# Recommender tower: 16-bit whole-number row numbers in the first and the last one-hot unit

## The edit

The row numbers of units 0 and 4 are kept as 16-bit whole numbers, and these units are compared with a column that holds k in every partition, in place of the constant k. Units 1 to 3 stay as they are. The third conversion on ScalarE becomes two instructions, and GpSimd makes the column once at the start.

```diff
+WHOLE_UNITS = (0, len(UNITS) - 1)
+WHOLE_TABLES = [t for u in WHOLE_UNITS for t in UNITS[u]]
...
-        hot_rows = sb("hot_rows", [128, ONE_HOT, SLAB], f16)
+        float_rows = sb("float_rows", [128, ONE_HOT - len(WHOLE_TABLES), SLAB], f16)
+        whole_rows = sb("whole_rows", [128, len(WHOLE_TABLES), SLAB], i16)
+        chunk_number = sb("chunk_number", [128, ROW_CHUNKS], f32)
...
+        def rows_of(u):
+
+            first, n = UNITS[u][0], len(UNITS[u])
+            if u in WHOLE_UNITS:
+                at = WHOLE_TABLES.index(first)
+                return whole_rows[:, at:at + n, :]
+            at = first - len(UNITS[0])
+            return float_rows[:, at:at + n, :]
...
+            nc.gpsimd.iota(chunk_number[:, :], pattern=[[1, ROW_CHUNKS]], base=0, channel_multiplier=0,
+                           allow_small_or_imprecise_dtypes=True).then_inc(chunk_number_made, 1)
...
-                nc.scalar.activation(hot_rows[:, lo:hi, :], hot_ids[:, lo:hi, :], ACT.Identity,
-                                     bias=minus_first_row[:, 0:1]).then_inc(hot_rows_made, 1)
+                runs = {0: [(0, 1)], 1: [(1, 3)], 2: [(3, 4), (4, 5)]}[part]
+                for first, end in runs:
+                    t, stop = UNITS[first][0], UNITS[end - 1][-1] + 1
+                    dst = rows_of(first) if end == first + 1 else float_rows[:, t - len(UNITS[0]):stop - len(UNITS[0]), :]
+                    last = nc.scalar.activation(dst, hot_ids[:, t:stop, :], ACT.Identity, bias=minus_first_row[:, 0:1])
+                last.then_inc(hot_rows_made, 1)
...
-                    nc.vector.tensor_scalar(hot[:, k, 0:n, :], hot_rows[:, first:first + n, :],
-                                            float(k), None, ALU.is_equal).then_inc(hot_made, 1)
+                    number = chunk_number[:, k:k + 1] if u in WHOLE_UNITS else float(k)
+                    nc.vector.tensor_scalar(hot[:, k, 0:n, :], rows_of(u), number, None, ALU.is_equal).then_inc(hot_made, 1)
...
+            dve.wait_ge(chunk_number_made, 1)
             make_hot(FIRST, 0)
```

More of the change, by code:

```diff
@@ L243, in build @@
         minus_first_row_made = sem("minus_first_row_made")
+        chunk_number_made = sem("chunk_number_made")
         ident_zeroed = sem("ident_zeroed")
@@ L562, in make_hot @@
             def make_hot(slab, u):
-                first, n = UNITS[u][0], len(UNITS[u])
+                n = len(UNITS[u])
                 for part, (lo, _) in enumerate(ID_PARTS):
```

## What the kernel has to compute

```python
e = jnp.stack([tbl_0[ids[:, 0]], ..., tbl_25[ids[:, 25]]], axis=1)
combined = jnp.concatenate([dense[:, None, :], e], axis=1)          # 2048 x 27 x 128
interactions = jnp.einsum('bfd,bgd->bfg', combined, combined)
iu, ju = jnp.triu_indices(27, k=1)
z = jnp.concatenate([dense, interactions[:, iu, ju]], axis=1)
h = jnp.concatenate([z, dense], axis=1)
h = jnp.maximum(h @ W_top1 + b_top1, 0.0)
h = jnp.maximum(h @ W_top2 + b_top2, 0.0)
y = h @ W_top3
```

## Baseline

| what | value |
|---|---|
| time, median of 3 | 391.86 us (390.75 to 392.21) |
| profiled execution's own time, span | 392.91 us, 391.1 us |
| TensorE (PE) busy | 356.2 us, 91% |
| GpSimd (POOL) busy | 274.9 us, 70% |
| VectorE (DVE) busy | 194.5 us, 50% |
| ScalarE (ACT) busy | 162.2 us, 41% |
| chain that ended last | POOL gathers L408 60%, issue 19%, PE 7% |
| gathers L408 | 272, 1008 ns each, 82.3 us of "issue" between them |
| comparisons L577 | 320, 109.8 us |

### One profiled run, no edit

One profiled execution on the slowest core, in us unless ns is written; L12 is line 12 of the kernel. 1 busy time (PEld: TensorE's weight loads), 2 busy tenths in 40 slices (PEclk: granted clock), 3 DMA queues, 4 the chain that ended last, 5 costly groups with the idle time before them and its releaser, 6 DMA issues.

```text
span 391.1 us, 8841 instructions
## 1 busy us (share of the span) xinstructions
PE 356.2 (91%) x3125; PEld 349.0 (89%) x3125; DVE 194.5 (50%) x519; ACT 162.2 (41%) x300; POOL 274.9 (70%) x279
## 2 busy tenths in 40 slices
PE   0555989999899999999999999999999999999987
PEld 0555979999799989999899989999899989999987
DVE  1488626774247640775247640775247640772213
ACT  2354474355323735245423725255423725235512
POOL 4787777777777777777777777777777777777000
PEclk9989799999999999999999999999999999999999
DMA  7999242642253322522253322632253222514030
GB/s 190 244 256 274 61 113 59 149 100 57 67 124 98 100 61 70 150 84 71 63 122 100 99 62 71 154 81 69 61 124 84 53 63 71 142 49 84 15 72 3
DMA packets 46283, 38.85 MB, mean 99 GB/s; under 512 B 32766, under 2 KB 39158, under 8 KB 46266
## 3 DMA queue, kind: packets, MB, share of 16 engines
q1 hardware_dynamic: 35390, 18.42, 19.3%
q0 software_dynamic: 8704, 17.84, 18.0%
q10 hardware_dynamic: 2172, 2.37, 2.4%
HBM read 33.06 MB, written 5.55 MB: 99 GB/s over the span
## 4 chain that ended last, share of the span: by engine, by line
POOL 60%; issue 19%; PE 7%; SPq 6%; DMA 6%; ACT 1%; POOLq 0%; ACTq 0%; DVE 0%
POOL rows L408 60%; SPq L292 5%; DMA hot_ids<-ids 3%; PE gram L743 2%; PE lookup L708 2%; DMA pair_products<-stage 1%; DMA rows<-tbl,idx 1%; DMA inter<-pair_products 1%; PE lookup L724 1%; PE mlp L767 0%; PE mlp L768 0%; PE mlp L769 0%; SPq L335 0%; PE lookup L767 0%; PE lookup L857 0%
## 5 line engine op out<-in xcount | busy, mean ns | idle before, releaser
L408 POOL DMA_INDIRECT rows<-tbl,idx x272 | 274.2, 1008 | 86.2 <-issue 82.3
L708 PE MATMUL lookup<-hot,table_high 125*128 125x256 f32 x576 | 147.7, 295 | 17.8 <-DVE table_low L582 13.7
L577 DVE TENSOR_SCALAR hot<-hot_rows 128x512 fp32r<-128x512 f16 (+1 forms) x320 | 109.8, 409 | 107.3 <-PE lookup L708 98.2
L708 PE MATMUL lookup<-hot,table_low 125*128 125x256 f32 x576 | 144.3, 289 | 0.0
L708 PEld LDWEIGHTS lookup<-hot,table_high 125*128 125x128 f32 x576 | 114.1, 198 | 19.5 <-issue 13.6
L708 PEld LDWEIGHTS lookup<-hot,table_low 125*128 125x128 f32 x576 | 114.1, 198 | 0.0
L743 PE MATMUL gram<-emb 128*104 128x104 f32 x1024 | 96.6, 255 | 1.1 <-ACT emb L280 0.6
L743 PEld LDWEIGHTS gram<-emb 128*104 128x104 f32 x1024 | 95.4, 172 | 1.6 <-issue 1.6
L472 ACT COPY stage<-gram 104x416 f32<-104x416 f32 x128 | 64.8, 506 | 31.8 <-PE gram L743 31.6
L280 ACT COPY emb<-lookup 128x512 f32<-128x512 f32 (+1 forms) x40 | 21.8, 544 | 104.6 <-PE lookup L708 101.3
L724 PE MATMUL lookup<-ident,rows 128*128 128x128 f32 x272 | 40.1, 277 | 12.7 <-ACT emb L283 9.3
(11 more groups left out here) (81 smaller groups left out, 277.3 us busy)
## 6 DMA issues: line engine op xcount, KB each, us to landing
pair_products<-stage SPq DMA_DIRECT2D x28, 169.0 KB
rows<-tbl,idx POOLq DMA_INDIRECT x272, 2.6
raw<-tbl SPq DMA_DIRECT2D x5, 448.0 KB
hot_ids<-ids SPq DMA_DIRECT2D x8, 256.0 KB, 3.4
raw<-tbl ACTq DMA_DIRECT2D x4, 448.0 KB
inter<-pair_products SPq DMA_DIRECT2D x15, 117.0 KB
hot_ids<-ids SPq DMA_DIRECT2D x8, 192.0 KB, 3.3
hot_ids<-ids SPq DMA_DIRECT2D x8, 128.0 KB, 3.3
```

Of the source, the lines that this page charges most:

```text
L408: nc.gpsimd.indirect_dma_start(rows[h][:, n * EMBED:(n + 1) * EMBED], None, tables[f], bass.IndirectOffsetOnAxis(idx[:, tile, f:f + 1], ax ...
L577: nc.vector.tensor_scalar(hot[:, k, 0:n, :], hot_rows[:, first:first + n, :], float(k), None, ALU.is_equal).then_inc(hot_made, 1)
L708: last = nc.tensor.matmul(lookup[fill % LOOKUP_BANKS][:, n * SLAB:(n + 1) * SLAB], part[t][:, k * EMBED:(k + 1) * EMBED], hot[0:ROW_PARTS, ...
```

## Forecast, written ahead of the run

GpSimd's gathers were taken to bound the middle of the kernel, TensorE close behind. Saving 0.38 us a slab, 3.0 us over eight slabs, gave 391.86 - 3.0 = 388.8 us, range 386.8 to 392.4 us.

## On the chip

Slower: a run takes 1.1% more time than it did.

The changed kernel took 396.32 us (median of 4 runs, 393.52 to 398.36) against 391.31 us before (390.60 to 392.21): a ratio of 1.0109 with a 95% interval of 1.0068 to 1.0151. It is slower by 1.1%, some 4.3 us by that ratio; the two medians lie 5.0 us apart, and single runs of one kernel spread over up to 4.8 us. In the profiled pair the span grew from 391.1 to 394.8 us.

What follows compares the result with a forecast made beforehand.

Steps and rivals of the forecast that it cites:

- The step that failed: In the first and last units' one-hot comparisons: whole numbers compared with a column run slower, at 0.68 us, and spare the gathers.
- the copy's rate: VectorE's 512-element copy out of PSUM needs 0.68 us; at that pace the first unit was put at about 4.8 us.
- the path: Middle of the kernel: GpSimd's gathers set the pace, TensorE close behind; GpSimd's savings come off the end until about 354 us.
- The terms of the sum: Gathers beside the first and last units: two x 0.14 us and one x 0.10 us, 0.38 us a slab, 3.0 us over eight.
- TensorE's waits: In each slab TensorE waits about 0.9 us for a gather's data or the copy that comes behind it.
- The rival that was named: In the changed comparisons: the new form keeps its rate and hold on GpSimd; time stays near 391.9 us; chance 0.38.
- The way to slower that was named: Comparisons become slow yet still hold GpSimd; two more gathers a slab are hit, 2.2 us, giving 394.1 us; slower 0.08.
- the last unit's later end: The last unit's comparisons, at about 2.8 us, delay the splits behind by half a microsecond, inside TensorE's slack.
- Copies out of PSUM leave the gathers alone: A gather takes 0.95 us beside a VectorE copy out of PSUM, against 1.09 and 1.04 us beside first- and last-unit comparisons.

## Afterwards

### Why the prediction was wrong

The prediction was 388.8 us, faster; the kernel became 1.1% slower (396.32 us against 391.31 us, ratio 1.0109, interval 1.0068 to 1.0151).

**The main cause.** Comparing with a column in place of a constant makes each comparison of unit 0, the first two one-hot tables, 0.05 us longer (eight take 3.25 us in place of 2.87 us), and the GpSimd gathers that run beside them are held up more: three of them take 1.18, 1.28 and 1.19 us in place of 1.09 us each. That is 0.38 us in a slab of 256 samples, on the engine that sets the pace. With the column alone, on 16-bit floats, the kernel took 395.55 us against 392.38 us (1.0101, interval 1.0045 to 1.0158), as much as the whole change lost. With the whole numbers and the split conversion alone it took 392.93 us (1.0014, interval 0.9989 to 1.0038).

**The step that failed** was "I expect the whole-number form with a column operand to run at the copy's rate and to leave the gathers alone". It ran at 0.41 us per 512 elements, far from the 0.68 us of the copy out of PSUM, and went on holding the gathers. No row had shown a whole-number source or a column operand, and the slower rate was a guess on which the entire saving hung. The Trainium skill ("VectorE: DVE Perf Modes", What auto-detection actually checks) ties the doubled two-port rate to one source and a destination in SBUF. The runs agree: with whole numbers and a constant, eight comparisons take 2.87 us, the same as with 16-bit floats.

**What was right: the path.** GpSimd's gathers set the pace, and comparisons beside them cost time at the end. With unit 0's comparisons cut to 16 of the 256 samples the kernel took 389.69 us against 392.38 us, 2.2 us less by the ratio (0.9944, interval 0.9921 to 0.9967), about the 2.0 us of two gathers x 0.14 us x seven slabs. The profiled runs say the same: in the eight kernels the gathers' busy time ranges from 270.6 to 278.5 us, and the time less that sum is 118.5 to 118.9 us in seven of them and 119.6 us in the eighth.

**The terms of the sum.** The prediction added its saving of 3.0 us up from three gathers a slab: two that lose 0.14 us beside unit 0, and one that loses 0.10 us beside the last unit. The trace before has three of 1.09 us beside unit 0, so the sum was short of one. By the copy's 0.68 us the first unit would have needed 5.4 us, not 4.8 us. TensorE's waits of 4.7 us in 250 us are 0.8 us a slab, not 0.9 us. None of these decided the outcome. No run freed all the gathers, so the 3.0 us that the sum promised for such a form stays untested.

**The rival that was named** held that the form keeps its rate and its hold on GpSimd, so that the time stays near 391.9 us. That is what the whole numbers with a constant did; it missed that the column adds time to every comparison. The way to slower that was named, slow comparisons that still hold GpSimd, at 394.1 us, came out nearest: the hold stayed, but the comparisons were 13% longer and not slow, and the same three gathers were hit harder rather than two more.

**The size.** The profiled span grew by 3.7 us and the gathers by 3.6 us. Added up over the whole kernel, the gathers beside unit 0 lost 2.9 us more than before. With the column alone, in both units or in unit 0 only, they lost 2.8 us more, and with the whole numbers alone no more than before; but all gathers together grew by 1.8 us with the column in both units and by 4.3 us with it in unit 0 only. So the cost beside unit 0 is steady, and the rest (0.7 us here, -1.0 and 1.5 us there) fits other gathers that now fall beside other VectorE work. One beside a copy out of PSUM and a split, in which VectorE parts 32-bit floats into a rounded part and the rest, took 1.14 us where its like before took 0.95 us. These sums are from one profile each, and that shift was not tested by itself.

**Where the loss sits.** With the column in unit 0 alone the kernel took 397.68 us against 392.38 us (1.0151, interval 1.0098 to 1.0203); in the last unit, a single table, alone 392.38 us against 392.02 us (0.9996, interval 0.9973 to 1.0019). The prediction put the last unit's later end inside TensorE's slack, and that held.

### What to carry to other kernels

Where VectorE holds up GpSimd and GpSimd sets the pace, price a VectorE instruction by what it does to the neighbour as well as by its own time: here 0.05 us on each of eight comparisons cost the gathers 0.38 us. A constant belongs in the instruction when it is the same in every partition; here the column cost time and gave nothing. And a saving that hangs on an instruction running in another mode than its neighbours needs a row that shows the mode; where there is none, forecast no gain.

### What the runs showed of the hardware

- A comparison with a per-partition column as operand takes about 0.05 us more than with a constant, at 512 elements (3.25 against 2.87 us for eight); a 16-bit whole-number source costs the same as a 16-bit float one (2.87 us).
- The hold on a gather does not grow in proportion to the comparison. Eight at 0.36 us each cost three gathers 0.14 us apiece; eight at 0.41 us cost them 0.23 to 0.33 us; 13% more length, about 1.9 times the loss (0.82 against 0.44 us over 0.945 us each). Cut to 208 of the 256 samples, the column form cost 0.14 us again. Beside the last unit, longer comparisons (2.39 against 2.19 us for eight) left the gathers at 0.94 us where they had taken 1.04 us, but a later gather, beside the splits, then took 1.16 us where two had taken 1.02 us. How the gathers' steps and the comparisons fall together was not resolved.
- Copies out of PSUM leave the gathers alone. The prediction read this from a gather that overlaps such a copy by only 0.13 us, but the traces bear it out: in the eight kernels' traces 102 gathers overlap nothing on VectorE but such copies, for 0.3 us or more, and every one took 0.94 to 0.96 us.
- The Trainium skill ("SBUF — State Buffer", SBUF: two separate sides) says that the port pair shared by VectorE and GpSimd is an exclusive lock held for the whole instruction. The traces fit a gather that is stopped for a part of one comparison, 0.14 to 0.33 us, rather than for all that run beside it: three gathers lost 0.82 us beside 3.25 us of comparisons.
